# Graph attention with residual and layer norm: attention probabilities transposed by VectorE and DMA in place of TensorE

**Profiler page.** One profiled execution on the slowest core, in us unless ns is written; L12 is line 12 of the kernel. 1 busy time (PEld: TensorE's weight loads), 2 busy tenths in 40 slices (PEclk: granted clock), 3 DMA queues, 4 the chain that ended last, 5 costly groups with the idle time before them and its releaser, 6 DMA issues.

```text
span 262.7 us, 5773 instructions; the slowest of 8 cores (261.8 to 262.7 us)
## 1 busy us (share of the span) xinstructions
PE 252.2 (96%) x2084; PEld 205.6 (78%) x2084; DVE 207.1 (79%) x387; ACT 176.8 (67%) x648; POOL 61.2 (23%) x83
## 2 busy tenths in 40 slices
PE   7899999999999999999999999999999999998990
PEld 7678888888888878788887878888787888876870
DVE  1649999878959598987949599895959899899644
ACT  3658696898669493837849483865929676689532
POOL 1030100039530703013260431108900100200003
PEclk9999999999999999999999999999999999999997
DMA  6999001405030230303040110405200010200104
GB/s 145 279 293 337 29 4 43 119 0 132 29 105 0 65 107 29 106 0 92 0 132 0 41 53 0 134 0 133 70 2 1 2 40 0 82 1 4 40 2 160
DMA packets 11837, 18.48 MB, mean 70 GB/s; under 512 B 1440, under 2 KB 3488, under 8 KB 11808
## 3 DMA queue, kind: packets, MB, share of 16 engines
q1 hardware_dynamic: 11520, 17.57, 22.9%
q10 hardware_dynamic: 288, 0.52, 0.5%
HBM read 13.90 MB, written 4.19 MB: 69 GB/s over the span
## 4 chain that ended last, share of the span: by engine, by line
PE 85%; DVE 4%; DMA 3%; SPq 3%; ACT 2%; issue 1%; POOL 0%; POOLq 0%; DVEq 0%; ACTq 0%
PE kq_bank L713 29%; PE pT_bank L713 29%; PE pT_bank L789 11%; PE scores L774 6%; PE oy_bank L806 5%; DMA probs<-Wv 3%; PE scores L713 2%; ACT probs L410 1%; SPq L244 1%; SPq L240 1%; DVE moments L598 1%; DVE probs L559 1%; DVE neg_max L545 1%; SPq L237 1%; PE kq_bank L806 1%
## 5 line engine op out<-in xcount | busy, mean ns | idle before, releaser
L410 ACT ACTIVATE probs<-probs,neg_max 128x128 f32<-128x128 f32 x256 | 99.0, 390 | 5.7 <-DVE neg_max L545 5.7
L537 DVE TENSOR_TENSOR probs<-scores,mask_add 128x512 f32<-128x512 f32 x64 | 41.1, 684 | 21.2 <-PE scores L774 11.7
L559 DVE TENSOR_TENSOR probs<-probs,inv_sum 128x512 f32<-128x512 f32 x64 | 47.7, 745 | 2.2
L410 ACT ACTIVATION_READ_ACCUMULATOR probs<-probs,neg_max 128x1 f32 x256 | 48.4, 189 | 0.0
L420 ACT ACTIVATE probsT<-pT_bank 128x512 f32<-128x512 f32 x64 | 34.8, 595 | 17.3 <-PE pT_bank L789 17.3
L403 ACT ACTIVATE k_all<-kq_bank,bias_cols 128x512 f32<-128x512 f32 x16 | 11.0, 685 | 44.3 <-PE kq_bank L713 44.1
L545 DVE TENSOR_REDUCE neg_max<-probs 128x4 f32<-128x512 f32 x64 | 40.8, 676 | 0.0
L789 PE MATMUL pT_bank<-ident,probs 128*128 128x128 f32 x256 | 34.6, 276 | 0.7 <-DVE probs L559 0.7
L789 PEld LDWEIGHTS pT_bank<-ident,probs 128*128 128x128 f32 x256 | 28.5, 140 | 5.8 <-DVE probs L559 1.3
L335 POOL TENSOR_TENSOR var_eps<-mean_var,eps 128x1 f32<-128x1 f32 x12 | 2.3, 189 | 119.3 <-DVE mean_var L602 119.3
L713 PE MATMUL kq_bank<-xT_hi,wk_hi 128*128 128x512 f32 x64 | 25.5, 399 | 1.2 <-DVE xT_lo L515 1.1
(11 more groups left out here) (116 smaller groups left out, 442.8 us busy)
## 6 DMA issues: line engine op xcount, KB each, us to landing
rows<-x SPq DMA_DIRECT2D x16, 256.0 KB, 4.3
result<-rows SPq DMA_DIRECT2D x14, 256.0 KB, 2.2
x_raw<-xT SPq DMA_DIRECT2D x8, 256.0 KB, 2.8
probsT<-xT SPq DMA_DIRECT2D x4, 256.0 KB, 6.2
adj_in<-adj SPq DMA_DIRECT2D x16, 64.0 KB, 6.0
probs<-Wv SPq DMA_DIRECT2D x4, 256.0 KB, 8.3
rows<-xT SPq DMA_DIRECT2D x4, 256.0 KB, 7.8
probs<-Wk SPq DMA_DIRECT2D x2, 256.0 KB, 5.4
```

The costliest lines, as they stand in the source:

```text
L410: last = nc.scalar.activation(probs[two][:, h, :], probs[two][:, h, :], ACT.Exp, bias=neg_max[:, two, h:h + 1], accum_out=exp_sum[:, two, ...
L537: nc.vector.tensor_tensor(probs[u % 2][:, heads(i), :], scores[:, :, i * S:(i + 1) * S], mask_add[:, g % 2, i, :].unsqueeze(1).broadcast_t ...
L559: nc.vector.tensor_tensor(probs[two][:, heads(i), :], probs[two][:, heads(i), :], inv_sum[:, two, heads(i)].unsqueeze(2).broadcast_to([P, ...
```

**Timings so far.**

| what | value |
|---|---|
| time, median of 3 runs | 264.88 us (264.04 to 266.23) |
| profiled execution, its time and its span | 264.5 us; 262.7 us (cores 261.8 to 262.7) |
| TensorE busy | 252.2 us, 96% of the span |
| VectorE busy | 207.1 us, 79% |
| ScalarE busy | 176.8 us, 67% |
| GpSimd busy | 61.2 us, 23% |
| DMA queue q1 | 17.57 MB, 22.9% of 16 engines' span |
| chain that ended last | TensorE 85%, VectorE 4%, DMA 3% |

**Reference program.**

```python
# x (128, 128, 512) float32, adj (128, 128, 128) int32, 16 heads of 32
q = heads(x @ Wq + bq); k = heads(x @ Wk + bk); v = heads(x @ Wv + bv)
scores = jnp.einsum('bhqd,bhkd->bhqk', q, k) * scale
scores = jnp.where(mask[:, None] == 0, -jnp.inf, scores)
attn = jax.nn.softmax(scores, axis=-1)
out = jnp.einsum('bhqk,bhkd->bhqd', attn, v)
out = out.transpose(0, 2, 1, 3).reshape(b, s, D_MODEL)
y = layernorm(x + out @ Wo + bo)
```

**Modification.** For units 0 to 13 the probabilities are no longer transposed by TensorE. VectorE transposes the 32x32 blocks within a batch's 4 heads into `turned_probs`, and 8 DMAs a unit (4 for each half of the batches) move the blocks into `probsT`, from which TensorE reads as before. For the keys to fall in their natural order behind that, they are written in a permuted order when they leave PSUM, and the mask likewise. Units 14 and 15 keep the transposes on TensorE. Of the four normalisations of units 0 to 13, GpSimd does those of batches 0 and 1, VectorE those of 2 and 3. Query and value evictions move from VectorE to ScalarE. The orders on all engines, the assignment of fills to units and the points at which transfers are issued change with it. TensorE's loop is now: scores of u, keys of u + 1, fill, queries of u + 1, fill, attention output of u - 1.

```diff
+    FIRST_T = LAST - 1
+    BLK = 32
+        turned_probs = sb("turned_probs", [P, 2, P // BLK, GB // 2, HC, BLK])
@@ sync
+            def move_blocks(u, half):
+                sp.wait_ge(turned, GB * u + 2 * half + 2)
+                if u == 0:
+                    sp.wait_ge(xT_lo_first, KC)
+                else:
+                    sp.wait_ge(o_done, u)
+                for a in range(P // BLK):
+                    sp.dma_start(probsT_blocks()[:, half, a, :, :, :].rearrange("p i j c -> p (i j c)"),
+                                 turned_probs[BLK * a:BLK * (a + 1), half, :, :, :, :].rearrange(
+                                     "p b i j c -> p (b i j c)")).then_inc(moved[half], 16)
...
+            for u in range(1, NU):
+                if u <= FIRST_T:
+                    move_blocks(u - 1, 0)
+                    move_blocks(u - 1, 1)
@@ gpsimd
+            def normalise(u, i):
+                two = u % 2
+                pool.wait_ge(inv_ready, GB * u + i + 1)
+                nc.gpsimd.tensor_tensor(probs[two][:, heads(i), :], probs[two][:, heads(i), :],
+                                        inv_sum[:, two, heads(i)].unsqueeze(2).broadcast_to([P, HC, S]),
+                                        ALU.mult).then_inc(probs_ready, 1)
...
+                if u < FIRST_T:
+                    normalise(u, 0)
                 if u >= KC and u + 4 < NB:
                     mask(u + 4)
...
+                if u < FIRST_T:
+                    normalise(u, 1)
@@ scalar, in the loop over u
+                oT_high(u - 2); exps(u, 0); k_out(u + 1); exps(u, 1); evict_v(u, A)
+                exps(u, 2); exps(u, 3); q_out(u + 1); (xT_high); evict_v(u, B)
@@ vector
+            def turn(u, i):
+                half = i // 2
+                if half == 0:
+                    dve.wait_ge(probs_ready, 2 * u + i + 1)
+                else:
+                    two = u % 2
+                    dve.wait_ge(inv_ready, GB * u + i + 1)
+                    nc.vector.tensor_tensor(probs[two][:, heads(i), :], probs[two][:, heads(i), :],
+                                            inv_sum[:, two, heads(i)].unsqueeze(2).broadcast_to([P, HC, S]),
+                                            ALU.mult).then_inc(own_ready, 1)
+                    dve.wait_ge(own_ready, 2 * u + i - 1)
+                upto(dve, moved[half], 64 * u)
+                nc.vector.transpose(turned_probs[:, half, :, i % 2, :, :].rearrange("p b j c -> p j b c"),
+                                    probs[u % 2][:, heads(i), :].rearrange("p j (b c) -> p j b c", c=BLK)
+                                    ).then_inc(turned, 1)
...
             for u in range(2, LAST):
+                oT_low(u - 2)
+                masked_scores(u, 0); maxima(u, 0); masked_scores(u, 1); maxima(u, 1)
+                turn(u - 1, 3)
+                statistics_of(u - 1, B)
+                masked_scores(u, 2); maxima(u, 2); inverse_sums(u, 0)
+                masked_scores(u, 3); maxima(u, 3)
+                residual_of(u, A); statistics_of(u, A)
+                inverse_sums(u, 1); turn(u, 0); result_of(u - 1, B)
+                inverse_sums(u, 2); turn(u, 1); residual_of(u, B)
+                inverse_sums(u, 3); result_of(u, A); turn(u, 2)
@@ tensor, in the loop over u
+                scores_of(u)
                 k_of(u + 1)
+                fill(u, A)
                 if u == 2:
                     attention_out(0)
-                probs_transposed(u - 1, 0)
-                probs_transposed(u - 1, 1)
-                scores_of(u)
-                probs_transposed(u - 1, 2)
-                probs_transposed(u - 1, 3)
                 q_of(u + 1)
+                fill(u, B)
                 if u > 1:
                     attention_out(u - 1)
@@ attention_out
-                    pe.wait_ge(pT_ready, GB * u + i + 1)
+                    if u < FIRST_T:
+                        pe.wait_ge(moved[i // 2], 64 * (u + 1))
+                    else:
+                        pe.wait_ge(pT_ready, t_count(u, i))
```

More of the change, by code:

```diff
@@ L88, in gnn_attention @@
         bias_cols = sb("bias_cols", [P, 3 * KC])
+        scaled_bias = sb("scaled_bias", [P, KC])
         bo_all = sb("bo_all", [P, D])
@@ L125, in gnn_attention @@
         exp_ready, inv_ready, probs_ready = sem("exp_ready"), sem("inv_ready"), sem("probs_ready")
-        pT_done, pT_ready = sem("pT_done"), sem("pT_ready")
+        own_ready = sem("own_ready")
+        late_ready, pT_done, pT_ready = sem("late_ready"), sem("pT_done"), sem("pT_ready")
+        turned, moved = sem("turned"), [sem(f"moved{i}") for i in range(2)]
+        bias_ready = sem("bias_ready")
         mask_ready, v_done, v_ready = sem("mask_ready"), sem("v_done"), sem("v_ready")
@@ L160, in v_batch, with filled_before @@
                 b = 2 * u + slot
[L161 to L164, removed]
+            elif r == 0:
+                b = u + 1 + slot
+            elif slot == A and r in (1, 3):
+                b = u + 1 + (r == 1)
             else:
                 return None
-            return b if b < NB else None
+            return b if KC <= b < NB or u < 2 else None
         def o_batch(u, slot):
             r = u % KC
-            if u >= KC and (r == 1 or (r, slot) in ((0, B), (2, A))):
-                return u - 4 + (r == 2 or (r, slot) == (1, B))
+            if u > KC and ((r == 1 and slot == B) or r == 2 or (r == 3 and slot == B)):
+                return u - 5 + (slot == B and r > 1)
+            return None
+        def filled_before(u, slot):
+            for w in range(u - 1, -1, -1):
+                if v_batch(w, slot) is not None:
+                    return v_ready, v_batch(w, slot) + 1
+                if o_batch(w, slot) is not None:
+                    return y_added, o_batch(w, slot) + 1
             return None
@@ L220, in splits_x, with t_count, probsT_blocks @@
         def splits_x(u):
[L222 to L225, removed]
+            return [(g, c) for g in range(2, NG) for c in range(KC)
+                    if u == (KC - 1 + min(c, 2) if g == 2 else KC * (g - 1) - 2 + c)]
+        def t_count(u, i):
+            return GB * (u - FIRST_T) + i + 1
+        def probsT_blocks():
+            return probsT[:].rearrange("p h q -> p (h q)").rearrange(
+                "p (n a i j c) -> p n a i j c", n=2, a=P // BLK, i=GB // 2, j=HC)
         block = ctx.enter_context(nc.Block())
@@ L279, in _ @@
             sp.dma_start(bo_all[:], bo.partition_broadcast(P)).then_inc(bo_loaded, 16)
[L280 to L284, removed]
+            for u in range(1, NU):
+                if u <= FIRST_T:
+                    move_blocks(u - 1, 0)
+                    move_blocks(u - 1, 1)
+                if u == 2:
+                    for b in range(GB):
+                        load_rows(b)
+                    load_x(2, 0)
+                    load_x(2, 1)
                 if u >= KC and u + 4 < NB:
@@ L288, in _ @@
                     store(b)
-                for g, c in splits_x(u):
+                for g, c in splits_x(u - 1):
                     if c < 2:
@@ L293, in _ @@
                         load_x(g + 1, c - 2)
-                if u + 1 < FINAL:
+                if 2 < u < FINAL - 1:
                     load_rows(u + 1)
-                elif u + 1 == FINAL:
+                elif u == FINAL:
                     for b in range(FINAL, NB):
                         load_rows(b)
+            store(FINAL - 1)
             for b in range(FINAL + 1, NB, 2):
@@ L364, in _ @@
             pool.wait_ge(cleared, 3)
-            for u in range(1, NU):
-                for b in o_batches(u - 1):
-                    inverse_deviation(b)
+            normalise(0, 0)
+            normalise(0, 1)
+            for u in range(1, LAST):
+                if o_batch(u - 1, B) is not None:
+                    inverse_deviation(o_batch(u - 1, B))
+                for g, c in splits_x(u - 1):
+                    xT_low(g, c)
                 if u == 2:
-                    for i in range(KC):
-                        w_low(O, i)
+                    w_low(O, 0)
+                    w_low(O, 1)
                 if u < KC:
@@ L374, in _ @@
                     mask(u + GB)
+                if u < FIRST_T:
+                    normalise(u, 0)
                 if u >= KC and u + 4 < NB:
                     mask(u + 4)
-                for g, c in splits_x(u):
-                    xT_low(g, c)
-                for b in o_batches(u + 1) if u < FINAL else ():
+                for b in o_batches(u + 1) if u < FIRST_T else ():
                     add_bo(b)
-                if u == FINAL:
-                    for b in range(FINAL - 3, NB):
+                if u == 2:
+                    w_low(O, 2)
+                if u < FIRST_T:
+                    normalise(u, 1)
+                if u == 2:
+                    w_low(O, 3)
+                if o_batch(u, A) is not None:
+                    inverse_deviation(o_batch(u, A))
+                if u == FINAL + 1:
```

(224 more changed lines are left out.)

29 lines of the change are left out of this document (7 added, 22 removed).

**Predicted.** TensorE limited the middle of the kernel at 15.15 us a unit; afterwards VectorE or waits were to set about 14.0 us, so 14 x 1.15 = 16 us off 264.9 gave a forecast of 248 us, range 239 to 259.

**After the run.** The kernel now needs 3.6% more time.

The kernel became slower: 275.01 us (median of four executions; 273.0 to 275.3 in the three compared), against 264.57 us, a ratio of 1.0358 with a 95% interval of 1.0277 to 1.0439. The loss is there too: the cores of before took 261.8 to 262.7 us.

What follows compares the result with a forecast made beforehand.

Steps and rivals of the forecast that it cites:

- the size of what is removed, and that it lies on the path: TensorE, middle of the kernel: two transpose pieces, 1.89 us of each 15.15 us unit, go from 14 of 16 units.
- the price of a block transpose: VectorE: four block transposes added a unit, estimated at 0.7 us each from the value eviction.
- VectorE or these waits set the pace at about 14.0 us a unit: Units without TensorE transposes: VectorE's work or waits, including those for GpSimd, hold a unit above 13.26 us, gaining 14 x 1.15 us.
- The wait for GpSimd: VectorE: two of the four block transposes a unit wait for GpSimd, where a 512-element instruction takes 1.3 us.
- should stay off the path: DMA moves: they have most of a unit before their heads are multiplied with the values, so no delay was expected.
- the last two units and the start barely change: Both ends of the kernel: the start and the last two units were expected to keep nearly their time.
- The strongest way to the other side: Block transposes at 1.4 us: VectorE needs 15 us a unit, TensorE waits, its clock falls; near 272 us. Slower by over 1%: 0.07.
- the floor of 238.4 us: Whole kernel: lowest time if all TensorE transposes of 14 units are saved, at most 26.5 us off 264.9.

**Why the prediction was wrong.**

The prediction was 248 us, 239 to 259, with 0.87 on faster; measured were 275 us, slower by 3.6%. (Its own sum, 16.1 us off 264.9, gives 248.8; nothing hangs on that.)

**The main cause.** A circle of waits through two programs that run in order, SyncE's and GpSimd's, cost 18.6 us of the 27 us between forecast and measurement, and turned a gain into a loss. SyncE issued a unit's adjacency load behind the block moves, which wait for VectorE's last transpose; GpSimd made the mask from it, and only behind that the normalisation for which VectorE's next transpose waited. VectorE stood 36.3 us before these transposes, and TensorE waited in turn. With GpSimd's two normalisations put ahead of its other work, and nothing else changed, that wait fell to 3.3 us and the kernel took 256.4 us (0.9692 of the kernel before) in place of 275, and so inside the range of the forecast. With only the adjacency load put ahead of the moves the wait halved and the kernel took 259.9 us. Two different cuts of the circle, in two different queues, both work; that makes it more than an argument.

**Right: the size of what is removed, and that it lies on the path.** The transposes took 1.89 us of each 15.15 us unit on TensorE, and a unit was put at 13.26 us without them. With the circle cut by GpSimd's order, nine of the eleven units from unit 4 on take 13.25 to 13.27 us.

**Right: the price of a block transpose.** It was estimated at 0.7 us from a 512-element eviction and measured 0.705 us. The Trainium skill, "VectorE: DVE Perf Modes", section "The three transpose paths", says that VectorE transposes 32x32 blocks only, not a whole 128x128; no run here tries a larger one, and this kernel shows what such blocks leave to do, 8 moves a unit at 0.6 us of SyncE each.

**Wrong: "VectorE or these waits set the pace at about 14.0 us a unit".** This is the step that failed. It added 0.74 us a unit to the 13.26 us without a row for them, and it lumped two things. VectorE's work fits: it was put at 12.2 us a unit and is 11.3 us with the circle cut (22.67 us busy in units 9 and 10, 26.52 us); and even with all four normalisations on it, 1.4 us a unit more, most units took 13.26 us and the kernel 262.5 us, below the change. The wait for GpSimd was named but priced at GpSimd's own instruction, 1.3 us. What was waited for was not that instruction but all that stood ahead of it in GpSimd's program: a mask held by a load (3.0 us in flight), itself behind four issues of 0.6 us, themselves behind a VectorE instruction. Going through the orders of SyncE and GpSimd in the diff would have shown that a mask wanted only one to four units later was put between this unit's two normalisations. The measured pace was 15.24 us a unit (core 6, from unit 4 to unit 14) in place of 14.0.

**Wrong: the moves "should stay off the path".** Their landing did: TensorE's attention product waited 1.2 us in all for moved blocks on core 6. Their issue did not. Eight issues a unit, half of them tied to VectorE's last transpose, sit ahead of every other load in the same queue.

**The clock made the longer waits dearer.** The prediction set a falling clock only against slower transposes. The trace shows TensorE idle 2.31 us and then matmuls 0.43 us apart, 0.23 apart once the clock is back; in the kernel with GpSimd's order mended an idle stretch of 3.19 us is followed by 5.5 us at a granted clock of 0.50. Behind idle stretches of 0.63 and 0.93 us it stayed at 1.00 (core 6, 136 to 140 and 185 to 190 us). The mean granted clock of core 6 fell from 0.992 to 0.960 over the span. The long waits are billed twice here, once for the wait and once for what TensorE does next.

**Wrong: "the last two units and the start barely change".** The keys are permuted in the last two units as well, and there the masked scores are written back to natural order, every fourth element: 1.07 us in place of 0.68, 8 times, on the chain that ends last. With keys and mask left in natural order for those two units, the end shortened by 2.5 us and the whole from 256.4 to 254.4 us. The Trainium skill, "SBUF — State Buffer", section "Door 1: The DMA port swizzle", says that consecutive accesses to one 16-byte line go at full bandwidth and each crossing to a new line pays; a step of four float32 is one line an element, and the trace agrees that it pays, 0.39 us per 512 elements. The same paragraph gives 4 float32 as the stride that is still free; here a step of 4 is not free, and the measurement decides.

**The strongest way to the other side was named wrongly.** It was put as block transposes of twice the estimated time, ending near 272 us. Its 15 us a unit would still have been no slower than the 15.15 us of before, so its 272 us lay on a price of the clock for which it had no row. The time came out close to that by quite another way, with transposes at their estimate; that is a coincidence.

**What stays open.** With the circle cut and the last units mended, 254.4 us is still 16 us above the floor of 238.4 us. On core 5, 5.3 us of it is one unit of 18.55 us, in which a late load of x holds ScalarE and TensorE idles 3.16 us; that is read from the chain and was not tried. The first four units gain next to nothing: with GpSimd's order mended the scores of unit 4 start at 65.11 us in place of 73.88, but 36 projection matmuls (8.2 us at 0.227 each) fewer are done by then. These now stand in the end, and from the scores of unit 14 on it takes 46.3 us in place of 37.2. Neither was taken apart.

**What to carry to other kernels.**

When work moves to another engine, price the wait for it by everything that stands ahead of the awaited instruction in that engine's program, loads and their place in the issuing queue included, and follow each such wait until it closes on itself or ends. If no engine is full after a change and the time does not fall, look for a circle: read the chain from one instruction to its next occurrence, and cut it at the piece that is not wanted yet. Prefetches belong ahead of transfers that depend on this unit's results.

**What the runs showed of the hardware that was not expected.**

A VectorE instruction can be held by a GpSimd instruction that runs beside it. In the run with GpSimd's normalisations first, a normalisation of VectorE met a split of x and a mask on GpSimd (core 5):

```profile
105.59 2.72 POOL L352 TENSOR_TENSOR xT_lo<-x_raw,xT_hi 128x512 fp32r<-128x512 f32 x2
...
107.08 1.78 DVE L660 TENSOR_TENSOR probs<-probs,inv_sum 128x512 f32<-128x512 f32 x1
108.28 1.22 POOL L360 TENSOR_SCALAR mask_add<-adj_in 128x128 f32<-128x128 int32 x1
```

It took 1.78 us, where the median of this instruction in the changed kernel is 0.681 us; it ends 0.55 us after the second split does, and the mask that follows is long as well (1.22 us, its mean before was 0.75). The Trainium skill, "SBUF — State Buffer", section "SBUF: two separate sides", says that a VectorE instruction with two SBUF inputs and a GpSimd instruction that reads SBUF exclude each other for their whole length. The trace agrees with that reading. It is no single case: in the changed kernel (core 6) 23 of VectorE's 28 normalisations meet no GpSimd instruction and take 0.66 to 0.69 us, and the other five, of 1.06 to 1.70 us, all start beside a GpSimd addition or subtraction of two tiles and end 0.54 to 0.55 us after it. The mean of VectorE's normalisations rose from 763 ns in the changed kernel (core 2) to 850 ns when GpSimd's work was brought closer to them (core 5), so the faster order pays a little for it.
